# Cross-attention with a soft mixture of experts: the stages behind the attention in another order

### What is the reference?

```python
def _L0_ffn_ref(x, ln_gamma, ln_beta, mu, scale, w1, b1, w2, b2):
    xn = _layernorm(x, ln_gamma, ln_beta)
    x_unit = _l2norm(xn, axis=-1)
    mu_unit = _l2norm(mu, axis=0)
    logits = jnp.einsum('bnd,des->bnes', x_unit * scale, mu_unit)
    dispatch = jax.nn.softmax(logits, axis=1)                       # over tokens
    combine = jax.nn.softmax(logits.reshape(B, N, E * S), axis=-1)  # over slots
    slot_in = jnp.einsum('bnd,bnes->besd', xn, dispatch)
    h = gelu(jnp.einsum('besd,edh->besh', slot_in, w1) + b1)
    slot_out = jnp.einsum('besh,ehd->besd', h, w2) + b2
    return jnp.einsum('besd,bnes->bnd', slot_out, combine)
x = x + xattn(_layernorm(x), ctx, ctx, ...)    # mLSTM-like attention, 8 heads, group norm
x = x + ffn(_layernorm(x), ...)
```

### What does the change do?

On GpSimd the last `head_rs` goes behind the normalisations of dispatch 0 and 1, and the powers `lnrs` and `norm` of the last batches change places with `dnorm`. TensorE and ScalarE take the last two reconstructions and their copies in two steps, k = 0 and k = 1, with the logits of batch 0 between them; at k = NB - 1 the slot product of batch 2 stands ahead of the transpose of the last input. VectorE takes `post_a(NB - 1)` and `post_b(NB - 2)` later, and in each step the maxima stand ahead of `lstats` and `post_b`. No operation is added or removed.

```diff
--- before.py
+++ after.py
@@ -531,17 +531,17 @@
 
             head_rs(NB - 2)
             norm(NB - 5)
-            head_rs(NB - 1)
-            dnorm(0)
             lnrs(NB - 3)
             norm(NB - 4)
+            dnorm(0)
             dnorm(1)
+            head_rs(NB - 1)
             lnrs(NB - 2)
+            dnorm(2)
             norm(NB - 3)
-            dnorm(2)
-            lnrs(NB - 1)
             norm(NB - 2)
             dnorm(3)
+            lnrs(NB - 1)
             dnorm(4)
             norm(NB - 1)
             for b in range(5, NB - 1):
@@ -719,14 +719,17 @@
                     edt(k - 3)
                 if 2 <= k <= NB + 1:
                     ecb(k - 2)
+                if k == 1:
+                    lsb(0)
+                if k == NB - 1:
+                    slot(k - 5)
                 if k < NB:
                     xnt(k)
-                if k == 0:
-                    heads(NB - 1, 0)
-                    heads(NB - 1, 1)
-                if 5 <= k:
+                if k <= 1:
+                    heads(NB - 1, k)
+                if 5 <= k and k != NB - 1:
                     slot(k - 5)
-                if 1 <= k <= NB:
+                if 2 <= k <= NB:
                     lsb(k - 1)
                 if k == 1:
                     sqn(NB - 4)
@@ -1099,14 +1102,17 @@
                     p_edT(k - 4) if k < NB + 3 else p_edT_last()
                 if 3 <= k <= NB + 2:
                     p_ecT(k - 3)
+                if k == NB - 1:
+                    p_slot(k - 5)
                 if k < NB:
                     p_xnT(k)
+                if k <= 1:
+                    recon(NB - 1, k)
                 if k == 0:
-                    recon(NB - 1, 0)
-                    recon(NB - 1, 1)
-                if 5 <= k:
+                    p_l(0)
+                if 5 <= k and k != NB - 1:
                     p_slot(k - 5) if k < NB + 4 else p_slot_last()
-                if 1 <= k <= NB:
+                if 2 <= k <= NB:
                     p_l(k - 1)
                 if 2 <= k <= NB + 1:
                     p_lT(k - 2)
@@ -1478,9 +1484,7 @@
             post_a(NB - 2)
             post_b(NB - 3)
             lnorm(NB - 4)
-            post_a(NB - 1)
             lstats(NB - 3)
-            post_b(NB - 2)
             for k in range(1, NB + 5):
                 if 4 <= k <= NB + 2:
                     edc(k - 4)
@@ -1490,21 +1494,26 @@
                     dnorm_last()
                 if 3 <= k <= NB + 2:
                     ecT(k - 3)
+                if k == 3:
+                    post_a(NB - 1)
+                if k == 4:
+                    lnorm(NB - 3)
+                if k == 5:
+                    lnorm(NB - 2)
+                if k == 6:
+                    lstats(NB - 1)
                 if 2 <= k <= NB + 1:
                     colmax(k - 2)
+                if k == 6:
+                    lnorm(NB - 1)
                 if k <= NB:
                     rowmax(k - 1)
-                if k == 2:
+                if k == 1:
+                    post_b(NB - 2)
+                if k == 4:
                     lstats(NB - 2)
-                if k == 3:
+                if k == 5:
                     post_b(NB - 1)
-                    lnorm(NB - 3)
-                if k == 4:
-                    lnorm(NB - 2)
-                if k == 5:
-                    lstats(NB - 1)
-                if k == 6:
-                    lnorm(NB - 1)
             edc_last()
             slot_last()
             dve.wait_ge(ec_sb, NT)
```

### Where does the old version spend its time?

The page is one execution under the profiler, slowest core; times in us unless marked ns, Lnnn a source line. Parts: engine busy times, 40 slices in busy tenths (PEclk is TensorE's granted clock), DMA queues, the critical chain, the costliest instruction groups (busy, mean ns, idle before and its releaser), DMA issues.

```text
span 180.7 us, 4468 instructions
## 1 busy us (share of the span) xinstructions
PE 160.3 (89%) x1651; PEld 118.1 (65%) x1651; DVE 140.4 (78%) x352; ACT 96.7 (53%) x247; POOL 88.8 (49%) x126
## 2 busy tenths in 40 slices
PE   6978999898977996999999967899799998699992
PEld 2455576565755673767678945789688887376681
DVE  6669999799999899999999987967825842455642
ACT  8736852546642653566676469788848862400000
POOL 5554358498454975599595981761424500000000
PEclk9999999999999997899999999999999999999999
DMA  4899590000110000000000900000000000003324
GB/s 128 248 293 351 128 201 19 1 10 4 30 35 11 3 6 7 0 5 4 4 0 12 224 4 0 4 0 0 0 0 4 2 0 4 0 0 119 117 83 150
DMA packets 14101, 9.97 MB, mean 55 GB/s; under 512 B 5480, under 2 KB 14064, under 8 KB 14080
## 3 DMA queue, kind: packets, MB, share of 16 engines
q1 hardware_dynamic: 14080, 9.69, 19.7%
HBM read 7.39 MB, written 2.10 MB: 53 GB/s over the span
## 4 chain that ended last, share of the span: by engine, by line
PE 41%; DVE 37%; issue 7%; ACT 4%; POOL 3%; SPq 3%; DMA 2%; ACTq 0%; DVEq 0%; POOLq 0%
PE PS L1149 8%; PE PS L1030 7%; DVE D L1328 5%; PE PS L1137 4%; PE PS L982 4%; DVE W L1328 4%; DVE NRM L1358 3%; DVE QKT L1394 3%; DMA X<-in_x 2%; PE PS L1120 2%; DVE VM L1181 2%; DVE ST L1371 2%; POOL SM L475 2%; DVE QKT L1387 2%; DVE VM L1186 2%
## 5 line engine op out<-in xcount | busy, mean ns | idle before, releaser
L475 POOL TENSOR_TENSOR SM<-SM,neghalf 128x16 f32<-128x16 f32 x8 | 23.5, 2935 | 11.9 <-DVE SM L1350 11.9
L982 PE MATMUL PS<-MU,QKT 128*128 128x256 f32 x64 | 15.3, 381 | 0.7 <-ACT QKT L665 0.6
L613 ACT ACTIVATE W<-PS 128x512 f32<-128x512 f32 x16 | 9.6, 598 | 11.5 <-PE PS L856 11.1
L613 ACT ACTIVATE D<-PS 128x512 f32<-128x512 f32 x16 | 9.5, 596 | 10.9 <-PE PS L856 7.4
L891 PE MATMUL PS<-QKT 32*128 32x128 f32 x256 | 11.8, 298 | 3.9 <-DVE D L1328 2.5
L1149 PE MATMUL PS<-QKT,VE 128*128 128x256 f32 x64 | 14.6, 384 | 0.0
L891 PEld LDWEIGHTS PS<-QKT 32*128 32x128 f32 x256 | 8.6, 185 | 8.5 <-DVE D L1328 4.9
L377 POOL TENSOR_TENSOR VE<-C,VM 128x248 f32<-128x248 f32 x16 | 10.2, 657 | 7.8 <-DVE VM L1191 5.4
L1149 PEld LDWEIGHTS PS<-QKT,VE 128*128 128x128 f32 x64 | 11.9, 190 | 2.7 <-DVE QKT L1525 1.2
L982 PEld LDWEIGHTS PS<-MU,QKT 128*128 128x128 f32 x64 | 11.8, 190 | 2.6 <-issue 1.1
L1535 DVE SCALAR_TENSOR_TENSOR QKT<-PS,RCI,Q 128x256 f32<-128x256 f32 x16 | 7.0, 479 | 7.9 <-PE PS L1149 7.9
(11 more groups left out here) (188 smaller groups left out, 436.1 us busy)
## 6 DMA issues: line engine op xcount, KB each, us to landing
X<-in_x SPq DMA_DIRECT2D x8, 256.0 KB, 4.1
C<-in_ctx SPq DMA_DIRECT2D x16, 128.0 KB, 3.8
W<-in_L_ffn_w SPq DMA_DIRECT2D x4, 512.0 KB, 7.4
out<-QKT SPq DMA_DIRECT2D x7, 256.0 KB, 2.1
MROW<-MHL SPq DMA_DIRECT2D x18, 4.0 KB
MU<-in_L_ffn_mu SPq DMA_DIRECT2D x1, 256.0 KB, 5.9
GROW<-GHL SPq DMA_DIRECT2D x16, 6.0 KB
B2R<-in_L_ffn_b SPq DMA_DIRECT2D x16, 16.0 KB, 1.7
```

The costliest lines, as they stand in the source:

```text
L475: pool.tensor_tensor(SM[:, u, 4], SM[:, u, 3], neghalf[:], ALU.pow).then_inc(gn_rs, 1)
L613: act.activation(DEC[b % 2][:, c, half:H:2, :], PS[:, arg_bank(v, half), :].rearrange("p (h i) -> p h i", h=HPC), ACT.Exp).then_inc(dec_sb, 1)
L982: mm = pe.matmul(PS[:, 1, c * ES:(c + 1) * ES], XNT[:, b % 2, k, c * P:(c + 1) * P], MU[:, k], start=(k == 0), stop=(k == DC - 1))
```

### What were the times without the change?

| | before |
|---|---|
| time, median of 3 runs (range) | 182.72 us (182.20 to 183.21) |
| the profiled execution, its own time | 182.44 us |
| its span | 180.7 us |
| TensorE busy | 160.3 us (89%) |
| VectorE busy | 140.4 us (78%) |
| ScalarE busy | 96.7 us (53%) |
| GpSimd busy | 88.8 us (49%) |
| mean granted TensorE clock | 0.991 |

### What was expected?

TensorE, starved at intervals by chains through VectorE and full behind, was taken as the bound: of about 5 us of closable gaps 4.3 are gained, 182.7 - 4.3 = 178.4 us, between 176.8 and 181.0 us.

### What happened to the run time?

New time over old: 0.9712, so faster.

| | before | after |
|---|---|---|
| time, median of 4 runs each | 182.46 us | 177.27 us (176.90 to 177.96) |
| ratio to before, 95% interval | | 0.9712 (0.9684 to 0.9740) |
| span of the profiled execution | 180.7 us | 175.2 us |
| last reconstructions to first expert product | 49.88 us | 44.34 us |

The kernel is 5.2 us faster; 178.4 us had been forecast, a gain of 4.3 us. The last line of the table is a stretch of the trace that is used from here on: from the scaling in the residual of batch 5 on VectorE (`post_b`, written to NRM) to the first matmul of the experts. The edit changes nothing ahead of it and nothing behind it. In the two profiled executions both ends of it are plain to see; the first pair is before, the second after.

A forecast was written before the change was run, and what follows sets the result against it.

The forecast's parts named there:

- TensorE is starved up to 120 us and full from 131 us: TensorE, 97 to 148 us: 4.1 us idle up to 120 us, no gap from 131; front gains reach the end.
- The first row maximum moves from 106.46 to 104.4 to 104.8 us: VectorE's queue after the attention: first row maximum 2 us earlier, first combine transpose from 108.3 to about 106.4 us.
- Logits 0 start 0.9 us earlier and help: TensorE at the last reconstructions: logits of batch 0 start after one reconstruction instead of two, about 0.9 us earlier.
- The power of 3 us no longer stands ahead of dispatch 0's normalisation: GpSimd: last batch's 3.13 us power moves behind, VectorE carries less; next dispatch transpose up to 3 us earlier.
- Slot product 2 fills a gap of 0.95 us: TensorE ahead of the last normalised input's transpose: slot product 2 placed there fills the 0.95 us gap.
- 5 us of gaps, 4.3 us of it gained: TensorE gaps that can close: about 4.1 + 0.95 = 5 us; VectorE's waits leave some, 4.3 us gained.
- The rival: GpSimd's power between dispatch 1 and 2 delays the last two batches, 5 us lost against 4 won: 183.8 us; slower 0.05.

The follow-up runs named there:

- the later deferrals alone: Kernel before, with statistics of batches 6, 7, layer norms of 5, 6 and residual of 7 later on VectorE, GpSimd's roots matching: 180.80 us against 182.27.

### Why was the prediction right, and the sizes and one reason that were not?

The kernel went from 182.46 to 177.27 us (ratio 0.9712); 178.4 us had been forecast, inside 176.8 to 181.0. **The main cause is the order of VectorE's queue behind the attention.** The times below that are called the stretch run from the scaling of batch 5 on VectorE, just behind the attention, to the first product of the experts: 49.88 us before, 44.34 us after, with nothing edited ahead of it or behind it. With the new order on VectorE and GpSimd alone the kernel took 178.89 us against 182.78 us of the kernel before on the same chip, 3.9 us of the gain; with the new order on TensorE and ScalarE alone it took 183.58 us, no gain at all. Before, TensorE ran dry for over half a microsecond four times between 97 and 120 us and once at 130 us. Three of these gaps, 1.17, 1.22 and 0.86 us, came because the maxima and reciprocals of the softmax stood on VectorE behind residuals and statistics whose results were wanted much later. The gap of 0.58 us ahead of the second logits waited for ScalarE's copy of the first, and the one of 0.95 us at 130 us for the last batch's layer norm.

GpSimd's order was changed together with VectorE's and not alone. The trace of before speaks against it as the cause: ahead of its first three normalisations of the dispatch weights GpSimd stood idle for 4.28, 0.99 and 0.60 us, each time for a reciprocal of VectorE. And with 1.9 us of statistics put back on VectorE, and nothing else, 1.2 us of gap came back.

The steps of the prediction, one by one. A row maximum is VectorE's work ahead of the exponentials whose transpose on TensorE is called the combine transpose; a reciprocal on VectorE and a normalisation on GpSimd come ahead of the dispatch transpose.

- *TensorE is starved up to 120 us and full from 131 us, so what is gained in front reaches the end.* Right. All of the gain, 5.54 us in the traces, lies between the last reconstructions and the first expert product.
- *The first row maximum moves from 106.46 to 104.4 to 104.8 us, the first combine transpose to about 106.4 us.* Right: 104.38 and 106.48 us. What left the queue ahead of this maximum was 0.72 us of small operations and 1.35 us of scaling and residual of batch 6 (called a normalisation pair in the prediction), together 2.07 us; the maximum came 2.08 us earlier.
- *Logits 0 start 0.9 us earlier and help.* The size was too small, 1.44 us (101.83 to 100.39), and little of it could be used: the stages behind these logits have to wait for VectorE anyway. On top of the new VectorE order the early logits took 0.4 us off the stretch. Alone they did harm. The second reconstruction goes back by two stages, and with the last batch's small operations still early in VectorE's queue, VectorE waited 1.46 us for it; the row maximum came later. So the TensorE part pays only together with the VectorE part. The prediction priced the small operations at their 0.7 us and did not see that wait; putting them and the power back cost 2.28 us of the stretch.
- *The power of 3 us no longer stands ahead of dispatch 0's normalisation, which lets the dispatch transpose come up to 3 us earlier.* The size was 3.45 us (113.23 to 109.78), a little over it; the part of the reason that rests on the power did not hold. With the small operations and the power put back in their old places GpSimd still waited 1.35 us for VectorE's reciprocal; only behind a reciprocal as early as with all of the change would the power have stood in the way, by about 0.8 us as estimated from the rows of that run. The trace of before says the same, on GpSimd's timeline:

```profile
112.23 0.95 POOL L529 TENSOR_SCALAR QKT<-QKT,DR 128x256 f32<-128x256 f32 x2 [4.28 <-DVE DR L1408]
...
116.79 0.94 POOL L529 TENSOR_SCALAR QKT<-QKT,DR 128x256 f32<-128x256 f32 x2 [0.99 <-DVE DR L1408]
...
120.08 0.94 POOL L529 TENSOR_SCALAR QKT<-QKT,DR 128x256 f32<-128x256 f32 x2 [0.60 <-DVE DR L1408]
```

  GpSimd had been idle for 4.28 us ahead of the first normalisation, the power long done. What brings it earlier is VectorE: 1.9 us of statistics, put back ahead of the reciprocals, alone brought back 1.2 us of gap and took the kernel to 178.49 us, against 182.27 us of the kernel before on the same chip.
- *Slot product 2 fills a gap of 0.95 us.* Right in kind, small in size: with this product back behind the last input transpose, and the rest of the change in place, the gap is 1.06 us and the stretch 1.30 us longer.
- *5 us of gaps, 4.3 us of it gained.* This is the term that was mis-sized, by 0.9 us in the time. The smaller part is that the gaps closed almost fully: idle time of TensorE over the 201 matmuls from about 97 us up to the logits of batch 6 fell from 5.17 to 0.60 us, 4.57 us, 0.27 us more than the 4.3 us. The larger part is that a gap costs more than the idle time listed with it, for which the sum had no term: four transposes behind a gap take 0.66 us, without one 0.44 us, and the same 201 matmuls took 0.94 us less once the gaps were gone. Together that is 5.51 us in the traces, 5.2 us in the time.
- *The rival: the power between dispatch 1 and 2 holds up the last batches, 183.8 us.* By its own terms, 5 us lost against 4 won from 182.7 us, it comes to 183.7 us. It did not happen. In the kernel after the power runs from 113.24 to 116.30 us, the root of batch 6 follows it, and the next dispatch transpose waits 0.22 us.

The Trainium skill, on its page "TensorE: Matmul & The Clock Gate", section "Architectural detail: the array is 16× 32×32, not 1× 128×128", states that ScalarE and VectorE are strict first-in, first-out queues. The runs agree for VectorE: with the small operations of batch 7 early and its reconstruction late, VectorE idled 1.45 and 1.46 us at the head of its queue, though statistics and residuals behind it could have been worked off.

The page "TensorE: Matmul & The Clock Gate" of the Trainium skill says in its section "Step-by-step: what each phase is for" that the drain of one matmul overlaps the fill of the next in a stream and is exposed for an isolated one. The 0.66 against 0.44 us for four transposes has that direction; how much of the 0.22 us is drain no run here separates.

The page "Perfetto Trace Analysis" of the Trainium skill, section "Optimization Strategy", advises to interleave regimes whose most-contended engine differs. The trace of before is such a case: between 108 and 120 us VectorE was busy for 10.43 of 12 us and TensorE for 9.50, and from 131 to 148 us TensorE for 16.96 of 17 us and VectorE for 9.41. The change moves VectorE's work that way: between 120 and 131 us VectorE was busy for 7.49 us before and for 9.06 us after. Behind that, in the kernel after, TensorE is still full and VectorE is not:

```profile
127.00:143.00 16.00, 15.97 (x96) 14.09 (x95) 9.39 (x21) 12.81 (x45) 5.47 (x9) 1.00 0.01 2
```

What stays open: how the gain of the front's part on VectorE divides between the residual of batch 6 behind the first row maximum and the last batch's small operations; what GpSimd's new order is worth by itself; and why the kernel with the later deferrals alone reaches this stretch 0.7 us later, so that its timed gain is 1.5 us where the stretch became 2.54 us shorter.

### What carries over to other kernels?

At a change of stages, order each queue by when its result is wanted by the engine that is short of work, not by batch: reductions that feed the next stage ahead of statistics that are read three steps later. When a producer is moved back on one engine, look at every queue that has its consumer at the old place, since an engine that takes its work in order stands still there with ready work behind it. When TensorE's idle time is summed up from a timeline, add a restart for every gap, taken from rows with and without a gap ahead of them.

### What did the runs show of the hardware?

A gap of 3.19 us on TensorE was followed by a fall of the granted clock: in the kernel with only TensorE's and ScalarE's order changed the clock was 0.66 in the 5 us behind 110 us, and eight products took 3.63 us, with 1.89 to 1.97 us elsewhere. Three of the ten runs of this kernel had a mean clock of 0.997 or more; 3.4 us at half the clock in 182 us would leave 0.991, so by this estimate the fall does not come in every execution. In all other traces the gaps in this stretch were 1.87 us or shorter, and the clock was 1.00 there. But the length of one gap does not decide it: in the trace of the kernel before, a gap of 1.45 us that ends at 69.36 us was followed by a granted clock of 0.50 from 69.82 to 73.22 us, and in the trace of the kernel after the same work, behind a gap of 1.44 us that ends at 69.37 us, kept 1.00. Both traces reach the scaling of batch 5 at the same time, 100.37 and 100.38 us, so this fall cost nothing there. The Trainium skill, page "TensorE: Matmul & The Clock Gate", section "What's actually happening", names 1.2 GHz for the idle and 2.4 GHz for the busy array; these two durations agree with it.
